# Rows of B and C as eight copies, C into PSUM by ScalarE, bf16 bias parts and products summed by transposes

### What is the reference?

```python
xn = layernorm(x)
# Mamba branch: 256 channels, 16 states per channel
x_in, z = split(xn @ W_in)
u = silu(causal_conv4(x_in) + conv_b)
B, C = split(u @ W_x)                      # 16 rows each
dt = softplus(u @ W_dt + b_dt)
h_t = exp(dt_t * A) * h_(t-1) + (dt_t * u_t) * B_t      # for each of 16 states
y = sum over states of h_t * C_t + u * D
s = (y * silu(z)) @ W_out
# FFN branch: inputs and weights rounded to 3 mantissa bits in blocks of 32
g = silu(lowprec(gelu(lowprec(xn, w_fc) + b_fc), w_proj) + b_proj)
out = x + s * g
```

### What was edited?

W_x is written as two blocks for TensorE, one for B and one for C. Each gives 16 rows in eight copies, four partitions apart within a group of 32 partitions, and a row's DMA reads eight copies where it read four. B is projected and copied to SBUF ahead of the quantisation of the second FFN weight; C is projected after dt and copied by VectorE after the second `weigh`. All sixteen rows of C are spread by DMA to `c_all`, where nine were, and for the seven states of VectorE ScalarE copies them from there to PSUM. The FFN biases are loaded to 96 partitions, split by GpSimd into three bf16 parts, and added by one bf16 matmul with a matrix that takes one row of each part. The row of b_dt is loaded by ScalarE's queue, first; the second half of x goes last there. Six bf16 matmuls on constants stand at TensorE's start. The products of the first fourteen states and u * D (now made by ScalarE as `skip`) are summed in PSUM by transposes that accumulate; the sum is copied to SBUF, turned back, and the product of state 14 is added by a matmul with the identity. The cut diff:

```diff
-R = 2 * NS
-COPIES = P // R
+COPIES = P // NS
+PORT = 4
+SPLIT = 3
+BIAS = SPLIT * 32
+WARM = 6
...
-D_COLS = {"w_dtb": NH * DTB, "w_x": NH * P}
+D_COLS = {"w_dtb": NH * DTB, "w_xb": NH * P, "w_xc": NH * P}
...
+LEFT_A_DVE, LEFT_A_PE, LEFT_B_DVE = 12, 9, 5
+WP_DVE, WP_PE, C_DVE = 7, 5, 1
 HID_DVE = 4
-HQ_ACT, Z_PE = 9, 4
+SKIP_ACT, HQ_ACT, Z_PE = 6, 9, 4
+C_ACT = {4: 2, 8: 3}
...
-            sp.dma_start(rows[:, :], rows_d).then_inc(ld_rows, 16)
             sp.dma_start(wd[:, :], wd_d).then_inc(ld_wd, 16)
             sp.dma_start(wf[:, :], wf_d).then_inc(ld_wf, 16)
+            sp.dma_start(rows_f[:, :], rows_f_d.broadcast_to([BIAS, f_width])).then_inc(ld_rows_f, 16)
             sp.dma_start(wp[:, :], wp_d).then_inc(ld_wp, 16)
             sp.dma_start(wz[:, :], wz_d).then_inc(ld_wz, 16)
 
-            def to_all(dst, r):
-                return sp.dma_start(dst, bct[r:P:R, :].unsqueeze(1).broadcast_to([COPIES, R, T]))
-
-
-            sp.wait_ge(s_bct, 1)
+            def to_all(dst, src, n):
+
+                first_copy = n // PORT * 32 + n % PORT
+                rows_n = src[first_copy:first_copy + 32 - n % PORT:PORT, :]
+                return sp.dma_start(dst[:, n, :], rows_n.unsqueeze(1).broadcast_to([COPIES, P // COPIES, T]))
+
+
+            sp.wait_ge(s_b_rows, 1)
             for n in range(NS):
-                to_all(b_all[:, n, :], n).then_inc(ld_b[n], 16)
-            for i, n in enumerate(POOL_STATES):
-                to_all(c_all[:, i, :], NS + n).then_inc(ld_c[i], 16)
+                to_all(b_all, b_rows, n).then_inc(ld_b[n], 16)
+            sp.wait_ge(s_c_rows, 1)
+            for n in range(NS):
+                to_all(c_all, c_rows, n).then_inc(ld_c[n], 16)
...
+            pool.memset(warm[:, :], 1.0).then_inc(s_fill, 1)
...
+            pool.wait_ge(ld_rows_f, 16)
+            for q in range(SPLIT):
+                rest = slice(0, BIAS - 32 * q)
+                if q:
+                    pool.wait_ge(s_part, q)
+                    pool.tensor_tensor(rows_f[rest, :], rows_f[rest, :], rows_p[rest, :], ALU.subtract).then_inc(s_rest, 1)
+                    pool.wait_ge(s_rest, q)
+                pool.tensor_copy(rows_p[rest, :], rows_f[rest, :]).then_inc(s_part, 1)
 
...
+            act.dma_start(rows[:, :], rows_d).then_inc(ld_rows, 16)
+            act.dma_start(wt[:, :], wt_d).then_inc(ld_wt, 16)
             act.dma_start(xt[:, TB:2 * TB, :], x_v[1]).then_inc(ld_x[1], 16)
-            act.dma_start(wt[:, :], wt_d).then_inc(ld_wt, 16)
...
+            def copy_c(q):
+
+                states = OWN_STATES[2 * q:2 * q + 2]
+                for n in states:
+                    act.wait_ge(ld_c[n], 16)
+                step = states[-1] - states[0] or 1
+                act.activation(halves(ps[:, C_BANK[q % len(C_BANK)], :])[:, 0:len(states), :],
+                               c_all[:, states[0]:states[-1] + 1:step, :], ACT.Copy).then_inc(s_c, 1)
+
+            act.wait_ge(s_c_rows, 1)
             own_decay(0)
             act.wait_ge(s_left, 1)
             own_decay(1)
+            act.wait_ge(s_weighed, NS)
+            copy_c(0)
+            act.wait_ge(s_decay, NS)
+            copy_c(1)
             act.wait_ge(p_fc, TB)
             for k in range(TB):
...
+                if n in C_ACT:
+                    q = C_ACT[n]
+                    act.wait_ge(s_hc, 2 * q - 2)
+                    copy_c(q)
+                if n == SKIP_ACT:
+                    for j in range(NH):
+                        act.activation(skip[:, j, :], xc[:, j, own], ACT.Copy, scale=d_skip[:, j:j + 1]).then_inc(s_skip, 1)
...
+            act.wait_ge(p_yT, LAST)
+            act.activation(flat(yT[:, :, :]), ps[:, Y_T, :], ACT.Copy).then_inc(s_yT, 1)
...
-            v.tensor_scalar(diagd[:, 0, :], ident[:, :], d_skip[:, 0:1], None, ALU.mult).then_inc(s_diag, 1)
...
+            v.wait_ge(p_b, 1)
+            v.tensor_copy(b_rows[:, :], ps[:, B_ROWS, 0:T]).then_inc(s_b_rows, 1)
+            v.wait_ge(p_xcT, 1)
+            v.wait_ge(s_dts_lead, 1)
+            v.tensor_tensor(ps[:, DTU, :], ps[:, XC_T, :], flat(dts_lead[:, :, :]), ALU.mult).then_inc(s_dtuT, 1)
+            v.wait_ge(p_dt_lead, 1)
+            v.wait_ge(s_fill, 5)
+            for a in range(TB):
+                lead = v.tensor_copy(lead_b[:, a, :].rearrange("p (g c) -> p g c", g=2)[:, :, ::GROUP + 1],
+                                     ps[:, DT_LEAD[a], DI:DTB].rearrange("p (g c) -> p g c", g=2))
+            lead.then_inc(s_lead_b, 1)
+
...
+                if n == C_DVE:
+                    v.wait_ge(p_c, 1)
+                    v.tensor_copy(c_rows[:, :], ps[:, C_ROWS, 0:T]).then_inc(s_c_rows, 1)
+                if n == WP_DVE:
                     v.wait_ge(p_wqT, 2)
                     v.tensor_copy(wqT[:, 1, :], ps[:, FFN_T, :].bitcast(BF16)[:, 0:HID]).then_inc(s_wqT, 1)
...
+            for _ in range(WARM):
+                pe.matmul(ps[:, CONV[1], :], warm[:, 0:P], warm[:, :], start=True, stop=True)
+            pe.wait_ge(s_fill, 2)
             pe.wait_ge(ld_rows, 16)
             for a in range(TB):
-                pe.matmul(ps[:, DT_LEAD[a], 0:DTB], ones_row[:, :], b_dtb, start=True, stop=False)
+                pe.matmul(ps[:, DT_LEAD[a], 0:DTB], ones_row[:, :], rows[:, :], start=True, stop=False)
...
+            def project_rows(bank, w, done):
+                for k in range(NH):
+                    mm = pe.matmul(ps[:, bank, 0:T], w[:, k, :], xc[:, k, own], start=(k == 0), stop=(k == NH - 1))
+                mm.then_inc(done, 1)
...
+            project_rows(B_ROWS, wxb, p_b)
...
-            pe.wait_ge(s_dts, 1)
-            for k in range(TB):
-                pe.matmul(ps[:, FC[k], :], ones_row[:, :], b_fc, start=True, stop=False)
+            pe.wait_ge(s_dts, NH)
+            project_rows(C_ROWS, wxc, p_c)
...
+                    pe.wait_ge(s_part, SPLIT)
+                    pe.wait_ge(s_take, SPLIT)
                     for k in range(TB):
-                        mm = pe.matmul(ps[:, FC[k], :], xqT[:, k, :], wqT[:, 0, :], start=False, stop=True)
-                        mm.then_inc(p_fc, 1)
+                        pe.matmul(ps[:, FC[k], :], take[:, :], b_fc, start=True, stop=False)
+                        pe.matmul(ps[:, FC[k], :], xqT[:, k, :], wqT[:, 0, :], start=False, stop=True).then_inc(p_fc, 1)
+                if n == WP_PE:
...
-            def spread_c(q):
-
-                for n in OWN_STATES[2 * q:2 * q + 2]:
-                    mm = pe.matmul(c_at(n), ident[0:R, NS + n:NS + n + 1].broadcast_to([R, P]), bct[0:R, :],
-                                   start=True, stop=True)
-                mm.then_inc(p_c, 1)
-
-            pe.wait_ge(s_weighed, NS)
-            spread_c(0)
-            pe.wait_ge(s_decay, NS)
-            spread_c(1)
-
-
-            pe.wait_ge(s_lefts, 1)
-            pe.wait_ge(s_diag, NH)
-            for j in range(NH):
-                pe.matmul(ps[:, Y, j * T:(j + 1) * T], diagd[:, j, :], xc[:, j, own], start=(j == 0), stop=False,
-                          skip_group_check=True)
+
+            def add_turned(src, first, last):
+                for a in range(TB):
+                    for j in range(NH):
+                        at = a * DI + j * P
+                        mm = pe.matmul(ps[:, Y_T, at:at + P], src[:, j, a * P:(a + 1) * P], ident[:, :], is_transpose=True,
+                                       start=first and at == 0, stop=last, skip_group_check=True)
+                mm.then_inc(p_yT, 1)
 
             def add(n):
                 if n in OWN_STATES:
                     pe.wait_ge(s_hc, OWN_STATES.index(n) + 1)
                 else:
                     pe.wait_ge(s_hc_pool, POOL_STATES.index(n) + 1)
-                pe.matmul(ps[:, Y, :], ident[:, :], flat(hs[:, n, :, :]), start=False, stop=(n == LAST - 1),
-                          skip_group_check=True).then_inc(p_y, 1)
-
+                add_turned(hs[:, n, :, :], n == 0, False)
+
+            pe.wait_ge(s_lefts, 1)
             add(0)
             add(1)
-            spread_c(2)
             add(2)
+            add(3)
             pe.wait_ge(s_left, 2)
             turn_left(1)
-            add(3)
-            spread_c(3)
...
-            for n in POOL_STATES[Z_PE:]:
+            for n in POOL_STATES[Z_PE:-1]:
                 add(n)
-            add(LAST - 1)
+            pe.wait_ge(s_skip, NH)
+            add_turned(skip, False, False)
+            pe.wait_ge(s_hc_pool, len(POOL_STATES))
+            add_turned(hs[:, POOL_STATES[-1], :, :], False, True)
+
+
+            pe.wait_ge(s_yT, 1)
+            for j in range(NH):
+                for a in range(TB):
+                    at = j * T + a * P
+                    pe.matmul(ps[:, Y, at:at + P], yT[:, a, j * P:(j + 1) * P], ident[:, :], is_transpose=True,
+                              start=(at == 0), stop=False, skip_group_check=True)
+            pe.wait_ge(s_hc, len(OWN_STATES) - 1)
```

(93 more changed lines are left out.)

7 lines of the change are left out of this document (1 added, 6 removed).

### Where does the old version spend its time?

How to read it: one execution, slowest core, us unless ns; L and a number is a source line. 1 busy time by engine, 2 the same in 40 slices (tenths; PEclk the granted TensorE clock), 3 DMA queues, 4 the chain that set the end, 5 groups by cost and what they waited for, 6 DMA issues and landing times.

```text
span 90.4 us, 1062 instructions; the slowest of 8 cores (87.4 to 90.4 us)
## 1 busy us (share of the span) xinstructions
PE 70.8 (78%) x230; PEld 37.0 (41%) x230; DVE 51.8 (57%) x103; ACT 38.4 (43%) x63; POOL 42.3 (47%) x36
## 2 busy tenths in 40 slices
PE   0009799999993999999999999059902999999970
PEld 0005488888631234343436642032202445634560
DVE  0266080989209199686910999998600099990241
ACT  0617112393883449889990233032000775810000
POOL 4305000037930916436360919092999985975000
PEclk9999999998887578888888888865555568888888
DMA  0979200000122222222222222222222222200001
GB/s 7 251 144 334 93 0 0 0 4 0 24 51 51 51 50 69 51 55 51 68 53 50 51 73 56 51 50 78 60 57 86 56 50 74 78 23 7 0 0 58
DMA packets 5004, 5.35 MB, mean 59 GB/s; under 512 B 261, under 2 KB 4357, under 8 KB 4998
## 3 DMA queue, kind: packets, MB, share of 16 engines
q1 hardware_dynamic: 4438, 4.82, 21.1%
q10 hardware_dynamic: 560, 0.46, 1.8%
HBM read 1.87 MB, written 0.13 MB: 22 GB/s over the span
## 4 chain that ended last, share of the span: by engine, by line
SPq 37%; PE 27%; DMA 19%; DVE 7%; issue 5%; POOL 1%; ACT 0%; DVEq 0%; POOLq 0%; ACTq 0%
SPq L256 36%; DMA c_all<-bct 14%; PE ps L767 13%; DMA rows_s<-rows 5%; PE ps L645 4%; PE ps L628 2%; PE ps L640 2%; DVE xc L463 2%; DVE wam L447 2%; POOL hs L320 1%; PE ps L807 1%; PE ps L633 1%; PE ps L788 1%; PE ps L794 1%; PE ps L812 1%
## 5 line engine op out<-in xcount | busy, mean ns | idle before, releaser
L306 POOL TENSOR_TENSOR dbu<-dtu,b_all 128x1024 f32<-128x1024 f32 x8 | 18.8, 2352 | 20.9 <-DMA b_all<-bct 20.9
L576 DVE TENSOR_TENSOR_SCAN hs<-ps,dbu 128x512 f32<-128x512 f32 x16 | 18.8, 1209 | 8.3 <-ACT ps L376 7.8
L767 PE MATMUL ps<-hs,ident 128*128 128x512 f32 x30 | 19.7, 802 | 0.2 <-POOL hs L320 0.2
L717 PE MATMUL ps<-weighed,lead_b 128*8 128x256 f32 x64 | 18.0, 449 | 1.5 <-DVE weighed L529 1.5
L376 ACT ACTIVATE ps<-dts,aneg 128x510 f32<-128x510 f32 x16 | 10.7, 685 | 12.2 <-DVE hs L576 12.2
L362 ACT ACTIVATE decay<-ps,aexp 128x512 f32<-128x512 f32 x16 | 10.1, 687 | 5.1 <-DVE weighed L529 4.9
L320 POOL TENSOR_TENSOR hs<-hs,c_all 128x512 f32<-128x512 f32 x9 | 11.3, 1266 | 2.0 <-DMA c_all<-bct 1.4
L529 DVE TENSOR_TENSOR weighed<-decay,ps 128x512 f32<-128x512 f32 x16 | 10.2, 680 | 1.4 <-PE ps L717 1.4
L717 PEld LDWEIGHTS ps<-weighed,lead_b 128*8 128x8 f32 x64 | 6.3, 101 | 11.6 <-issue 11.6
L767 PEld LDWEIGHTS ps<-hs,ident 128*128 128x128 f32 x30 | 6.8, 245 | 7.7 <-issue 7.5
L628 PE MATMUL ps<-rows_s,ones_row 1*128 1x272 f32 x4 | 2.1, 689 | 6.8 <-DMA rows_s<-rows 6.8
(11 more groups left out here) (116 smaller groups left out, 88.8 us busy)
## 6 DMA issues: line engine op xcount, KB each, us to landing
b_all<-bct SPq DMA_DIRECT2D x16, 128.0 KB
c_all<-bct SPq DMA_DIRECT2D x9, 128.0 KB
wd_s<-wd SPq DMA_DIRECT2D x1, 400.0 KB, 6.4
wt_s<-wt ACTq DMA_DIRECT2D x1, 256.0 KB, 5.2
wf_s<-wf SPq DMA_DIRECT2D x1, 256.0 KB, 6.7
wp_s<-wp SPq DMA_DIRECT2D x1, 256.0 KB, 6.8
wz_s<-wz SPq DMA_DIRECT2D x1, 256.0 KB, 7.0
wa_s<-wa SPq DMA_DIRECT2D x1, 143.5 KB, 5.0
```

The lines of the kernel that those rows point to most:

```text
L306: pool.tensor_tensor(dbu[:, n, :, :], dtu[:, :, :].unsqueeze(1).broadcast_to([P, 2, NH, T]), b_all[:, n, :].unsqueeze(2).broadcast_to([P, ...
L576: v.tensor_tensor_scan(flat(hs[:, n, :, :]), ps[:, DECAY_BANK[n % len(DECAY_BANK)], :], flat(dbu[:, n, :, :]), 0.0, ALU.mult, ALU.add).the ...
L717: mm = pe.matmul(ps[0:GROUP, STATE[g], 0:DI], lead_b[:, a, n * GROUP:(n + 1) * GROUP], weighed[:, n % W_SLOTS, a * DI:(a + 1) * DI], start ...
L767: pe.matmul(ps[:, Y, :], ident[:, :], flat(hs[:, n, :, :]), start=False, stop=(n == LAST - 1), skip_group_check=True).then_inc(p_y, 1)
```

### What were the times without the change?

| what | value |
|---|---|
| time, median of 3 | 91.11 us (91.03 to 91.66) |
| time of the profiled execution | 91.99 us |
| span of its slowest core | 90.4 us (cores: 87.4 to 90.4) |
| TensorE busy (matmul) | 70.8 us, 78% of the span |
| VectorE busy | 51.8 us, 57% |
| GpSimd busy | 42.3 us, 47% |
| ScalarE busy | 38.4 us, 43% |
| chain that ended last | SyncE queue at line 256 36%, TensorE 27%, the DMAs to c_all 14% |

### What happened to the run time?

Change in run time: -8.8%.

| | before | after |
|---|---|---|
| time, median of 4 | 91.27 us (91.03 to 91.66) | 83.39 us (82.96 to 84.99) |
| ratio of the times | | 0.912, 95% interval 0.906 to 0.918 |
| span of the slowest core | 90.4 us | 81.7 us |
| VectorE busy | 51.8 us | 57.7 us |
| TensorE busy (matmul) | 70.8 us | 55.6 us |

The kernel is 7.9 us faster; the forecast was 83.0 us. The total fits by luck: terms behind it were wrong both ways and cancelled each other.

The account below looks back on a forecast made before the run. The broadcast of B and C was taken as the bound: row 14 of C at 58 us, 16 us of scans to 74, 2 us to 76, 5.2 us of end, span near 82; predicted 83.0 us, 79.5 to 87.0 in 8 of 10.

Parts of the forecast that it names:

- What bound the kernel: Whole kernel before: the broadcast of B and C bounds it, about 2.06 us a row, with GpSimd waiting 20.9 us for B.
- The rate of a row: Broadcasts of B and C: eight copies give about twice the engines and half the period, 1.2 us a row.
- The wait for row 14 of C: ScalarE after the fourth decay: it stops until row 14 of C, the 31st transfer, lands at 58 us.
- 16 us of scans and small steps: After row 14 of C lands: eleven scans of 1.17 us, products and small steps take 16 us, to 74.
- way to the other side: Broadcasts: the period stays at 2.4 us for another reason, row 14 of C lands at 97 us, time about 115 us.
- The start: Before B's broadcast: bias row first saves 2 to 2.5 us, B ahead of quantisation about 1 us; B out near 19 us.
- The bias row and its matmuls: TensorE's start: wait and four matmuls (6.78 + 2.15 us) done before normalised x at about 6.2, giving 2 to 2.5 us.
- The end: After the scans: turn back and last product add 2 us, to 76; gate, output matmuls and store take 5.2 us.
- TensorE kept up: TensorE's sums: it keeps up, since a product costs four transposes instead of 1.1 to 1.3 us.

### Why the total was right, and several of its terms were not

**What bound the kernel: right.** The forecast held that the broadcasts of B and C bound it, so that nearly all the gain would be theirs. With the eight copies put alone into the old kernel it took 81.56 us (ratio 0.892) against 91.38, while the whole change took 83.39 us (ratio 0.912). The main cause of the measured gain is that a row now takes 0.69 us of the DMAs instead of 2.34 (131,072 bytes at 191 and at 56 GB/s). GpSimd had waited 20.9 us for rows of B, and now waits for none. In the run with the eight copies alone the quantisation of the hidden layer came 8.7 us sooner (65.35 to 56.65), VectorE's last product 6.5 us (80.77 to 74.25) and the gate product 10.5 us (85.33 to 74.85), as TensorE's backlog was gone too; the time fell by 9.8 us. The clock is not the cause of the whole change's gain: the median core had a mean granted clock of 0.88 and a span of 88.5 us before, 0.87 and 80.0 us after.

**The rate of a row: mis-sized.** "With eight copies I expect about twice the engines and half the period: 1.2 us a row." It was 0.69. (1.2 is half of 2.34 us, the bytes of a row over 56 GB/s; half of the 2.06 us that the forecast names would be 1.03.) The step took the number of engines as the only limit, from a DMA share of 0.24. The place of the copies was the larger one. Eight copies 16 partitions apart gave 117 GB/s, 1.12 us a row and 89.55 us; four copies 8 apart gave 97 GB/s, 1.35 us a row and 96.09 us; four copies 32 apart, those of before, 56 GB/s; eight copies 4 apart, the change, 191. Between two layouts with the same number of copies the rate moves by 1.7 (97 over 56) and 1.6 (191 over 117). The Trainium skill (SBUF — State Buffer, Door 1: The DMA port swizzle) says that bits 4 to 2 and bit 6 of the partition number choose the DMA port, so that partitions 0 and 32 share one. By that rule the four layouts reach 4, 4, 2 and 8 ports in the order just told. The runs agree in the order of the rates, and the level stretches gave 25.5 GB/s a port (51 over two, 102 over four), somewhat under the 27.2 that the same section of the Trainium skill gives.

**The wait for row 14 of C: did not come.** The forecast let ScalarE stop until 58 us for the 31st transfer, and counted 16 us of scans and small steps behind it. With 0.69 us a row it had landed long before: all 32 rows were through the queue at 46.3 us, and no wait for C is in the trace. With eight copies 16 apart that wait did appear, up to 63.6 us. The scan that was to follow it started at 58.7 us all the same, because VectorE had got there late by its own work. Without the two errors below it would have started near 52 us, an estimate (58.7 less 5.6 us of start and 1.5 us of small instructions). So a rate that was forecast too slow and a start that was forecast too fast met at 58 us, and that is luck. The forecast's way to the other side, 2.4 us a row and 115 us in all, did not come; by its own terms (19 + 2 + 31 x 2.4, then 16, 2 and 5.2) it would have been about 119 us.

**The start: wrong in sign.** The forecast had the start 3 us shorter, B going out near 19 us, since bias row and quantisation leave its way. It went out at 24.6. The new order of ScalarE's queue puts the second half of x behind 256 KB of taps; it landed 8.5 us after its issue, and VectorE waited 4.8 us for it. With the two loads exchanged, the kernel took 81.13 us, by the ratios 3.0 us less (0.879 against 0.912), and seven of the eight cores copied B at 19.2 to 20.7 us, against 21.3 to 24.1 in the changed kernel. So the forecast of 19 us nearly holds where x keeps its place in the queue; the step that failed is the load that it left out. The eighth core copied B at 22.3 us, with late taps and TensorE at a granted clock of 0.50. The bias row and its matmuls did leave the way, as said: TensorE was through with them at 5.8 us instead of 8.9.

**VectorE's small instructions: left out.** While GpSimd works without rests, some of VectorE's small instructions last as long as GpSimd's. From the changed kernel's timeline, VectorE and then GpSimd:

```profile
28.89 1.21 DVE L580 TENSOR_SCALAR aneg<-aexp 128x16 f32<-128x16 f32 x1
...
30.61 2.11 DVE L602 TENSOR_TENSOR first_x<-dts,aneg 128x32 f32<-128x32 f32 x1
...
45.20 1.41 DVE L626 TENSOR_TENSOR dbu<-dbu,lefts 128x8 f32<-128x8 f32 x1
...
28.80 1.26 POOL L332 TENSOR_TENSOR dtu<-dts,xc 128x512 f32<-128x512 f32 x1
30.33 4.67 POOL L338 TENSOR_TENSOR dbu<-dtu,b_all 128x1024 f32<-128x1024 f32 x2 [0.27 <-POOL dtu L332]
```

These three took 0.16, 0.18 and 0.17 us before, so 4.2 us more in sum; the distance from the copy of B to the first scan grew by 1.5 us (21.1 us before, 22.65 after; over the eight cores it was 16.8 to 21.1 before and 22.7 on each after). `aneg` ends at 30.10, with GpSimd's product at 30.06; `first_x` ends at 32.72, with the first of GpSimd's two products of 2.35 us from 30.33 on. In the kernel with the eight copies alone they took 0.87, 1.81 and 1.61 us. The kernel before shows the same with and without GpSimd at work. Its cores 2 and 5, VectorE's `dbu` and the product of GpSimd next before it:

```profile
37.98 1.79 DVE L565 TENSOR_TENSOR dbu<-dbu,lefts 128x8 f32<-128x8 f32 x1
37.39 2.36 POOL L306 TENSOR_TENSOR dbu<-dtu,b_all 128x1024 f32<-128x1024 f32 x1 [2.50 <-DMA b_all<-bct]
...
42.76 0.17 DVE L565 TENSOR_TENSOR dbu<-dbu,lefts 128x8 f32<-128x8 f32 x1
39.77 2.36 POOL L306 TENSOR_TENSOR dbu<-dtu,b_all 128x1024 f32<-128x1024 f32 x1 [2.68 <-DMA b_all<-bct]
```

On core 2 GpSimd's product runs until 39.75 and `dbu` ends at 39.77; on core 5 GpSimd has been resting since 42.13. On three cores (2, 3 and 7) `dbu` started within such a product and took 1.79 to 2.12 us, ending 0.02 to 0.03 us after it; on the five others it started in a rest and took 0.17. So GpSimd's work beside it is what makes it long. The Trainium skill (SBUF — State Buffer, Who interferes with whom) has VectorE's instructions with two SBUF inputs and GpSimd's reads block one another for a whole instruction, and those of the 2-port modes too; the ends that fall together agree.

**The end: right.** Sum ready near 76 us and 5.2 us from there was forecast; the last sum ended at 76.6 and the span at 81.7. TensorE kept up, as forecast, but the reason given, that a product costs four transposes, was not needed: with sums by matmuls the kernel took 83.98 us beside 83.39 on the same chip, within the intervals, and the last matmul of the sum started at 75.87 us beside 75.61.

### What carries over to other kernels?

When a DMA spreads one row to many partitions, count both the engines that it keeps busy and the memory ports that its source copies stand on, and measure GB/s in each layout: here the same eight copies gave 117 or 191 GB/s. Run the part that carries the gain alone: the rest of this change cost 1.8 us, and exchanging two loads turned that into a gain of 1.2 us. Look at all cores before explaining a difference by the slowest one: its B was copied 1.8 us sooner by the exchange, the median core's 2.7 us. A load that starts a chain stands ahead of larger ones in its queue, and the larger one's own user is looked at too.

### What did the runs show of the hardware that was not expected?

- The rate of a broadcast between partitions fits two limits in the four layouts tried: about 24 GB/s for each DMA engine at work (96 with four, 192 with eight) and about 25.5 GB/s for each memory port that the source copies reach (51 with two, 102 with four, the ports counted by the rule of the Trainium skill, SBUF — State Buffer, Door 1: The DMA port swizzle). Where rows on other ports follow one another, the rate rises for a moment (from 51 up to 98, from 102 up to 191).
- Instructions of 0.16 to 0.18 us on VectorE grew to 1.2 to 2.4 us in the changed kernel, beside multiplications of GpSimd without rests, and one of them did so in the kernel before (1.79 to 2.12 us on three cores, 0.17 on five), while VectorE's products of 0.68 us with one operand in PSUM kept their length.
- The second half of x, 128 KB, took 8.5 us to land behind 256 KB of the same queue, and 4.1 us ahead of it; the taps took 3.8 and 8.3 us. What the first won the other lost, with the DMA engines at a share of 0.80 to 1.02 between 2 and 10 us.
